# First two attention steps of a two-layer attention and expert kernel reordered, with fourteen products of zeros in between

## The edit

- On TensorE, step 0 makes its first query product ahead of the conditions of tiles 4 to 7, and step 1 makes its query products one by one between head transposes and scores, as the later steps do, where before all four followed the scores. The condition products of tiles 1 to 7 write other banks.
- Fourteen products of zeros are put on TensorE: five before and three after the first row transposes, six ahead of the conditions of tiles 4 to 7.
- The first query piece is loaded ahead of `x`, and the query norm's weights, the mask and the identity behind the last query piece.
- The root of tiles 1 to 7 is split in two (1 to 3, 4 to 7), and the splits of `wo` move into step 1, two of its four low parts to GpSimd.
- Of the eight gathers for the second layer's conditions, two stay in step 0 and six move to the last step, ahead of `root`.

```diff
         @block.sync
...
             sp.wait_ge(s_crow[0], 16)
-            sp.dma_start(xin[:, 1:T, :], x_v[:, 1:T, :]).then_inc(s_x[1], 16)
+            load_piece(2)
             sp.dma_start(cosT[:], c_cos).then_inc(s_tab[0], 16)
...
-            load_piece(2)
-            sp.dma_start(wa[:, 0:H, :].rearrange("p h d -> p (h d)"), row_to_all(qn_w)).then_inc(s_tab[1], 16)
-            sp.dma_start(mask[:], c_mask.bitcast(BF16)).then_inc(s_msk, 16)
-            sp.dma_start(identb[:], c_identb.bitcast(BF16)).then_inc(s_msk, 16)
+            sp.dma_start(xin[:, 1:T, :], x_v[:, 1:T, :]).then_inc(s_x[1], 16)
             for n in range(3, NPIECE + NWO):
                 sp.wait_ge(s_wst[n - 2], 16)
                 load_piece(n)
+                if n == NPIECE - 1:
+                    sp.dma_start(wa[:, 0:H, :].rearrange("p h d -> p (h d)"), row_to_all(qn_w)).then_inc(s_tab[1], 16)
+                    sp.dma_start(mask[:], c_mask.bitcast(BF16)).then_inc(s_msk, 16)
+                    sp.dma_start(identb[:], c_identb.bitcast(BF16)).then_inc(s_msk, 16)
...
         @block.tensor
...
+            def keep_clock(b, n):
+                zeros = x1[:, T, :].bitcast(BF16)
+                for _ in range(n):
+                    pe.matmul(b, zeros[:, 0:P], zeros, start=True, stop=True)
...
                 if t0:
                     pe.wait_ge(s_x[1], 16)
                     pe.wait_ge(s_wbd[0], 2 * BT)
                     cond0(1, T // 2)
+                if end:
+                    output(CUTS[0], CUTS[1], par)
+                if q:
+                    q_columns(0, 1)
+                if t0:
+                    pe.wait_ge(s_vc, 1)
+                    keep_clock(X3[:], 6)
                     pe.wait_ge(s_wbd[0], 3 * BT)
                     cond0(T // 2, T)
-                    pe.wait_ge(s_res, T)
-                if end:
-                    output(CUTS[0], CUTS[1], par)
-                if q and (wo or not mid):
-                    q_columns(0, 1)
                 if mid:
                     pe.wait_ge(s_qrot, 2 * t)
                     heads_T(3)
                     pe.wait_ge(s_trD, 2 * t - 1)
                     heads_T(4)
-                if q and (wo or not mid):
+                if q:
                     q_columns(1, 2)
                 if mid:
                     pe.wait_ge(s_trA, 3 * t)
                     pe.wait_ge(s_trD, 2 * t)
                     scores()
...
                 if q:
-                    if wo:
-                        next_rows_T()
-                    q_columns(0 if mid and not wo else 2, 4)
-                    if not wo:
-                        next_rows_T()
+                    next_rows_T()
+                    q_columns(2, 4)
+                if t0:
+                    pe.wait_ge(s_res, T)
...
+            keep_clock(X1[:], 5)
             rows_T(0)
+            keep_clock(X1[:], 3)
             step(0, 0, mid=False, wo=False, t0=True)
...
         @block.gpsimd
...
-            def step(t, par, q=True, mid=True, k=True, end=False):
+            def wo_low(i):
+                pool.wait_ge(s_wh, NPIECE + i + 1)
+                r = slice(4 * i, 4 * i + 4)
+                nc.gpsimd.tensor_tensor(wo_l[:, r, :], wo_raw[:, r, :], wo_h[:, r, :].bitcast(F32),
+                                        ALU.subtract).then_inc(s_wlp, 1)
+
+            def step(t, par, q=True, mid=True, k=True, low=False, end=False):
...
+                if low:
+                    wo_low(2)
+                    wo_low(3)
                 if end:
+                    for i in range(2, T):
+                        gather(1, i, s_crow1)
                     root(0, T - 2)
...
-            for t in range(4):
+            pool.wait_ge(s_ms, 2)
+            nc.gpsimd.tensor_tensor(rms[:, 1:4], rms[:, 1:4], mhalf[:, 1:4], ALU.pow).then_inc(s_rms, 1)
+            for t in range(2):
                 gather(1, t, s_crow1)
-            pool.wait_ge(s_ms, 2)
-            nc.gpsimd.tensor_tensor(rms[:, 1:T], rms[:, 1:T], mhalf[:, 1:T], ALU.pow).then_inc(s_rms, 1)
-            for t in range(4, T):
-                gather(1, t, s_crow1)
+            pool.wait_ge(s_ms, 3)
+            nc.gpsimd.tensor_tensor(rms[:, 4:T], rms[:, 4:T], mhalf[:, 4:T], ALU.pow).then_inc(s_rms, 1)
             step(0, 0, mid=False, k=False)
-            step(1, 1)
+            step(1, 1, low=True)
...
         @block.vector
...
                 if t0:
                     rows0(1, T // 2)
                     dve.wait_ge(s_crow[2], 16 * (T - T // 2))
                     place(0, wbd0, T // 2, T)
-                    piece_low(2)
-                    rows0(T // 2, T)
+                    dve.wait_ge(s_ssq, 4)
+                    V.tensor_scalar(rms[:, 1:4], ssq[:, 1:4], 1.0 / D, EPS, ALU.mult, ALU.add).then_inc(s_ms, 1)
                     piece_low(3)
-                    dve.wait_ge(s_ssq, T)
-                    V.tensor_scalar(rms[:, 1:T], ssq[:, 1:T], 1.0 / D, EPS, ALU.mult, ALU.add).then_inc(s_ms, 1)
-                    piece_low(4)
                     dve.wait_ge(s_rms, 2)
                 if q:
...
                 if t0:
+                    rows0(T // 2, T)
+                    piece_low(4)
+                    dve.wait_ge(s_ssq, T)
+                    V.tensor_scalar(rms[:, 4:T], ssq[:, 4:T], 1.0 / D, EPS, ALU.mult, ALU.add).then_inc(s_ms, 1)
+                    rows_low(t + 1, 1 - par)
                     piece_low(5)
                     dve.wait_ge(s_tab[1], 16)
                     tables(0, H)
+                if mid and not wo:
+                    piece_low(NPIECE)
...
-                    if not wo:
-                        piece_low(NPIECE + 2)
-                    if q and wo:
+                    if q:
                         rows_low(t + 1, 1 - par)
...
-                    if q and wo:
+                    if q:
                         q_mean()
...
-                    if not wo:
-                        piece_low(NPIECE + 3)
-                if q and not wo:
+                if t0:
                     q_mean()
-                    rows_low(t + 1, 1 - par)
...
+                if mid and not wo:
+                    piece_low(NPIECE + 1)
```

More of the change, by code:

```diff
@@ L255, in adaln_moe_program @@
         s_wl = sem("piece_low")
+        s_wlp = sem("output_piece_low_by_pool")
         s_c0 = sem("cond0_rows")
@@ L380, in adaln_moe_program, with cond_bank @@
         NTR = len(tr_bank)
+        def cond_bank(t):
+            if t == 0:
+                return qbanks[:, 0, 0:D]
+            return [X0, X1][(t - 1) // 2 % 2][:, (t - 1) % 2 * D:((t - 1) % 2 + 1) * D]
         FRONT = H // REP
@@ L510, in cond0 @@
                     if t >= 4:
-                        pe.wait_ge(s_res, t - 3)
-                    pe.matmul(qbanks[:, t % 4, 0:D], wbd0[:, t, :], xin[:, t, :],
+                        pe.wait_ge(s_res, (4, 3, 3, 5)[t - 4])
+                    pe.matmul(cond_bank(t), wbd0[:, t, :], xin[:, t, :],
                               start=True, stop=True).then_inc(s_c0, 1)
@@ L620, in q_columns, with next_rows_T @@
                         columns(qbanks[:, n, :], n + 2, par).then_inc(s_q, 1)
+                def next_rows_T():
+                    pe.wait_ge(s_kpost, t + 1)
+                    rows_T(t + 1)
                 if t0:
@@ L643, in step @@
                     scores()
-                def next_rows_T():
-                    pe.wait_ge(s_kpost, t + 1)
-                    rows_T(t + 1)
                 if q:
-                    if wo:
-                        next_rows_T()
-                    q_columns(0 if mid and not wo else 2, 4)
-                    if not wo:
-                        next_rows_T()
+                    next_rows_T()
+                    q_columns(2, 4)
+                if t0:
+                    pe.wait_ge(s_res, T)
                 if wo:
@@ L683, in _ @@
             pe.wait_ge(s_cst, 16 * 2)
+            pe.wait_ge(s_zero, 3)
+            keep_clock(X1[:], 5)
             rows_T(0)
+            keep_clock(X1[:], 3)
             step(0, 0, mid=False, wo=False, t0=True)
@@ L687, in _ @@
             step(1, 1, wo=False)
-            pe.wait_ge(s_wl, NPIECE + NWO)
+            pe.wait_ge(s_wl, NPIECE + NWO // 2)
+            pe.wait_ge(s_wlp, NWO // 2)
             with pe.Fori(1, T // 2) as i:
@@ L1041, in step @@
                 if t0:
+                    piece_high(3)
+                    piece_high(4)
                     squares0(1, T // 2)
-                    piece_high(3)
+                    piece_high(5)
                     squares0(T // 2, T)
-                    piece_high(4)
-                    piece_high(5)
+                if mid and not wo:
+                    piece_high(NPIECE)
+                    piece_high(NPIECE + 1)
                 if mid:
                     heads_copy(t, 3)
-                if q and (wo or not mid):
+                if mid and not wo:
+                    piece_high(NPIECE + 2)
+                    piece_high(NPIECE + 3)
+                if q:
```

(20 more changed lines are left out.)

## The computation

```python
def _cond(x, cond, weights):
    return jnp.einsum('bct,bcd->bdt', x, weights[cond])

def _L0_ffn_ref(x, ...):             # 256 features, 16 query heads, 4 key/value heads of 128
    h = rmsnorm(x, ln1_w)
    q, k, v = h @ wq, h @ wk, h @ wv
    q, k = rope(rmsnorm(q, qnorm_w)), rope(rmsnorm(k, knorm_w))
    attn = softmax(causal(q k^T / sqrt(128)))
    x1 = x + (attn v) @ wo
    t = rmsnorm(x1, ln2_w)
    # router, top 2 of 8 experts, silu(t wg) * (t wu) through wd, weighted
    return x1 + moe

x = x + _L0_ffn_ref(_cond(x, itok_B_1_198, L0_cond_weights), ...)
x = x + _L1_ffn_ref(_cond(x, itok_B_0_7, L1_cond_weights), ...)
```

## Where the time went without the edit

| | before |
|---|---|
| median of 3 runs | 449.82 us (448.4 to 453.12) |
| the profiled execution's own time | 452.19 us |
| span of the profile | 449.4 us |
| TensorE matmul busy | 399.4 us (89%) |
| VectorE / ScalarE / GpSimd busy | 282.3 (63%) / 196.6 (44%) / 203.6 us (45%) |
| mean granted TensorE clock | 0.97 |

### Its profile

One profiled execution on the slowest core, in us unless ns is written; L12 is line 12 of the kernel. 1 busy time (PEld: TensorE's weight loads), 2 busy tenths in 40 slices (PEclk: granted clock), 3 DMA queues, 4 the chain that ended last, 5 costly groups with the idle time before them and its releaser, 6 DMA issues.

```text
span 449.4 us, 7679 instructions
## 1 busy us (share of the span) xinstructions
PE 399.4 (89%) x2587; PEld 322.5 (72%) x2587; DVE 282.3 (63%) x684; ACT 196.6 (44%) x499; POOL 203.6 (45%) x221
## 2 busy tenths in 40 slices
PE   1585779999999999879899999998999999999836
PEld 0464558898988888766788888675777777777624
DVE  2577886777878778873665555696444444444416
ACT  3366243544544354365424335654444444444510
POOL 4685131312122131255455552137777777777510
PEclk9969889999999999989999999999999999999968
DMA  5981000000000007306997000202233333333259
GB/s 177 305 240 23 2 1 0 1 1 0 0 0 0 0 0 192 91 2 184 226 254 157 1 1 0 72 24 82 95 106 105 98 101 107 103 105 98 82 193 297
DMA packets 36714, 39.65 MB, mean 88 GB/s; under 512 B 5345, under 2 KB 31889, under 8 KB 36561
## 3 DMA queue, kind: packets, MB, share of 16 engines
q1 hardware_dynamic: 31521, 26.72, 21.1%
q0 software_dynamic: 5024, 12.59, 8.8%
q10 hardware_dynamic: 144, 0.00, 0.0%
HBM read 31.05 MB, written 8.26 MB: 87 GB/s over the span
## 4 chain that ended last, share of the span: by engine, by line
PE 74%; DVE 8%; DMA 6%; POOL 5%; issue 3%; ACT 3%; SPq 1%; DVEq 0%; POOLq 0%; ACTq 0%
PE qbanks L820 13%; PE bank L839 9%; PE bank L503 7%; PE bank L505 7%; PE bank L504 7%; PE qbanks L503 5%; PE qbanks L505 5%; PE qbanks L504 5%; PE bank L533 3%; POOL crows L1256 2%; PE qbanks L810 2%; PE bank L829 2%; DMA back<-expert_rows 2%; PE bank L543 2%; PE bank L553 2%
## 5 line engine op out<-in xcount | busy, mean ns | idle before, releaser
L820 PE MATMUL qbanks<-w,xT 128*128 x188 | 63.6, 461 | 1.0 <-ACT xT L1168 1.0
L1372 POOL DMA_INDIRECT expert_rows<-yb,sidx x47 | 46.4, 987 | 19.2 <-issue 10.7
L1364 POOL DMA_INDIRECT xg<-feature_rows,gidx x47 | 45.8, 975 | 14.2 <-issue 13.0
L839 PE MATMUL bank<-w_s,aT 88*128 x188 | 48.5, 379 | 1.4 <-DVE aT L1757 1.4
L1763 DVE TENSOR_TENSOR prod<-h,qbanks 128x176 f32<-128x176 f32 x47 | 15.8, 337 | 52.1 <-ACT h L1176 52.1
L839 PEld LDWEIGHTS bank<-w_s,aT 88*128 88x128 f32 x188 | 35.4, 189 | 14.1 <-issue 1.9
L1317 POOL TENSOR_TENSOR qk<-qk,rot 128x512 f32<-128x512 f32 x16 | 20.6, 1287 | 49.8 <-DVE rot L1461 49.8
L820 PEld LDWEIGHTS qbanks<-w,xT 128*128 128x128 f32 x188 | 32.0, 190 | 11.3 <-issue 1.4
L503 PE MATMUL bank<-wo_h,oT_h 128*128 128x256 f32 x128 | 36.8, 288 | 0.7 <-DVE oT_l L1602 0.7
L505 PE MATMUL bank<-wo_h,oT_l 128*128 128x256 f32 x128 | 35.8, 280 | 0.0
L504 PE MATMUL bank<-wo_l,oT_h 128*128 128x256 f32 x128 | 35.7, 279 | 0.0
(11 more groups left out here) (241 smaller groups left out, 1091.2 us busy)
## 6 DMA issues: line engine op xcount, KB each, us to landing
w<-in_L_ffn_w_routed SPq DMA_DIRECT2D x4, 1408.0 KB
back<-expert_rows SPq DMA_DIRECT2D x7, 512.0 KB, 6.6
w_s<-in_L_ffn_w_routed SPq DMA_DIRECT2D x2, 1408.0 KB
wqkv<-in_L_ffn_wq SPq DMA_DIRECT2D x4, 512.0 KB, 6.8
wo_raw<-in_L_ffn_wo SPq DMA_DIRECT2D x4, 512.0 KB, 4.3
wa<-in_L_ffn_qnorm_w SPq DMA_DIRECT2D x1, 1024.0 KB, 10.1
wg_s<-in_L_ffn_wg SPq DMA_DIRECT2D x2, 512.0 KB, 5.6
wu_s<-in_L_ffn_wu SPq DMA_DIRECT2D x2, 512.0 KB, 6.7
```

What stands on the lines that cost most here:

```text
L820: last = pe.matmul(qbanks[:, 2 + i % 2, 0:2 * HID], xT[i % 2][:, k, :], w13[:, k, bass.ds(e, 1), :].rearrange("p a n -> p (a n)"), start=k ...
L839: last = pe.matmul(down_bank[i % 2][:, 0:D], aT[i % 2][0:HC, k, :], w2_s[0:HC, k, bass.ds(e, 1), :].rearrange("p a n -> p (a n)"), start=k ...
L1364: nc.gpsimd.indirect_dma_start(xg[i % RING][:], None, feat[:, :], bass.IndirectOffsetOnAxis(ap=gidx[:, i:i + 1].bitcast(U32), axis=0),).th ...
L1372: nc.gpsimd.indirect_dma_start(yrows[:, :], bass.IndirectOffsetOnAxis(ap=sidx[:, i:i + 1].bitcast(U32), axis=0), yb[i % RING][:], None,).t ...
```

## A guess before measuring

The prediction took a chain through every engine in turn, with TensorE waiting, as the bound in the first two steps, and VectorE's in-order wait in the last: 449.8 - 3.5 + 7.4 = 453.7 us; predicted 453.5 us, range 448.5 to 457.5.

## On the chip

Slower: a run takes 0.93% more time than it did.

The changed kernel takes 453.97 us (median of 4 runs, 453.93 to 454.11) against 449.85 us for the kernel before (448.40 to 453.12): a ratio of 1.0093, 95% interval 1.0066 to 1.0120. It is 0.9% slower. Its profiled execution took 453.95 us, with a span of 451.4 us.

What follows compares the result with a forecast made beforehand.

Steps and rivals of the forecast that it cites:

- The term of the last step: Last step: six gathers ahead of the root delay scaled rows, softmax, values and features by 7.4 us.
- The step that failed in the small: Last step, kernel before: VectorE's scaled rows at 184.84 us had waited for the root begun at 183.15 us.
- The gain of the first two steps: First two attention steps: shorter waits and moved query products make step 2 start 3.5 us earlier.
- step 0's query root: Step 0, GpSimd: moving the gathers out of the way starts this root 1 to 2 us earlier than 36.89 us.
- a subtraction moved there: End of step 1, VectorE: the subtraction moved there costs back 1.2 us.
- the largest term: Step 1: two query products moved ahead of the scores give back 3.3 us between turned probabilities and values.
- A slower clock on the moved products: Step 1: slower clock after TensorE's idle stretches doubles its moved products, the gain vanishes, 7.4 us stay: 457 us.
- The products of zeros: TensorE: they fit in waits and only serve the clock, which can add or cost about 1 us.
- The sum: Whole kernel: 449.8 - 3.5 + 7.4 = 453.7 us, about 0.9% more, most likely within 1% on the slow side.

Runs made afterwards that it cites:

- the last two experiments: The kernel before with six gathers moved behind the last step's root, ratio 0.9990; the changed kernel with its six gathers back in step 0, ratio 0.9990.

## Looking back

### Why the prediction was right, and which of its steps were not

**The main cause.** The changed kernel is 0.9% slower because six gathers of the second layer's condition rows now stand ahead of a root on GpSimd's list in the last attention step. Each holds GpSimd 0.94 to 1.01 us with 0.30 us to the next, so the root of the mean squares, ready to start at 178.1 us, starts at 185.5 us. VectorE's scaled rows wait 6.97 us for it, and the softmax of the last tile waits behind them. With the two swapped, the root first and the gathers behind it, the changed kernel took 447.77 us, 0.7% less than the kernel before (ratio 0.9929, 0.9905 to 0.9953). With the gathers alone moved ahead of the root, in the kernel before, the wait was 6.99 us and the kernel 1.1% slower. In the kernel before, the gathers ahead of the root and the gathers behind it gave ratios of 1.0113 and 0.9990, 5.5 us apart (3.2 to 7.9 us by the intervals). That is the cause taken away and the cause put in by itself.

The Trainium skill says in PSUM — Partial Sum Buffer, section "Engine vs sequencer instructions", that the queues of ScalarE, VectorE and GpSimd are strictly first in, first out. The trace agrees: scores that TensorE had finished at 181.5 us were turned by VectorE only at 188.5 us, after the scaled rows that stood ahead of them. In DMA: Bandwidth & Descriptors, section "SWDGE vs HWDGE vs iDMA", it says that GpSimd itself computes the descriptors of a DMA that it issues. The trace agrees so far that each gather holds GpSimd for 0.94 to 1.01 us; what it does in that time no run here shows.

**The term of the last step: right, a little too large.** The prediction priced the six gathers' delay at 7.4 us, with no slack behind it. Measured are 6.97 us of waiting. The step that failed in the small: it took the scaled rows to have waited for the root in the kernel before. They had not. The root ended there at 184.49 us, while VectorE was in a copy, and the scaled rows began as that copy ran out, at 184.84 us; so the root had 0.35 us to spare, and that comes off. VectorE's timeline before:

```profile
184.23 0.69 DVE L1468 COPY qT<-bank 128x512 f32<-128x512 f32 x1 [1.16 <-PE bank L533]
```

From the scaled rows to the end the traces of the kernel before and of the changed kernel take 264.6 and 264.5 us, so nothing behind swallowed the delay.

**The gain of the first two steps: size right, reason only in part.** The prediction expected 3.5 us at the start of step 2. With the root first the kernel is 0.71% faster than before (0.47 to 0.95%), which is 3.2 us of 450 us (2.1 to 4.3). Between one trace of each of these two kernels step 2 began 3.25 us earlier (57.26 instead of 60.51 us), and terms of about the expected sizes stand in it: step 0's query root started 1.9 us earlier, the stretch from the scores to the values fell from 10.34 to 7.08 us, and the one from the values to step 2 grew by 1.3 us, where the prediction had put 1.2 us for a subtraction moved there. One term it left out: the scores came 0.6 us later after the first query transposes.

The step that failed is the reason for the largest term. Before, the probabilities were turned at 54.3 us and the values began at 57.6 us, and the prediction put these 3.3 us down to step 1's four query products, of which two now run ahead of the scores. But TensorE was done with the products, and with the transposes of the next tile's rows behind them, at 55.84 us, and then stood for 1.77 us. What ended just ahead of the values, and what they wait for in the kernel's text, was the low part of the next rows on VectorE, which ended at 57.51 us:

```profile
55.46 0.38 PE L526 MATMUL bank<-ident,hn 128*128 128x128 f32 x2
...
56.90 0.61 DVE L1474 SCALAR_TENSOR_TENSOR hT_l<-bank,lnw,hT_h 128x128 fp32r<-128x128 f32 x2 [0.17 <-ACT hT_h L998]
```

The change also moved the row transposes ahead of the last two products and this low part ahead of the probabilities' sum. In the changed kernel with only the interleaving undone (the four products behind the scores, that low part behind the turned probabilities) the values began 0.6 us after the probabilities, not 3.3 us, and the stretch from the scores to the values grew by 0.9 us. And ahead of the scores the two moved products have a price: in the changed kernel, where TensorE's granted clock was 0.50 there, the scores came 6.50 us after the first query transposes, against 4.78 us without these products; in the trace with the gathers back in step 0, where the clock stayed at 1.00, they came after 4.90 us. A slower clock on the moved products was the prediction's own way to lose the gain; it came, and the scores came 1.6 us later for it. By the timed runs undoing the interleaving cost 2.8 us (0.5 to 5.1 us), but from the first transposes to step 2 the traces show 17.81 us without it and 17.82 us with it. So how much of the 3.2 us is the interleaving's stays open, and that the sum came out is in part luck.

**Where the gain comes from** is known only so far: neither the gathers' leaving step 0 by itself, with the gathers behind the root (ratio 0.9990, 0.9959 to 1.0021) nor the reordering by itself with the gathers still in step 0 (0.9990, 0.9961 to 1.0018) is worth a measurable time, and both together are worth 3.2 us. With the reordering and the gathers in step 0, the query mean was ready at 34.83 us and its root started at 35.61 us, behind the last gather; in the changed kernel it started with the mean. That fits a shared limit, where one delay hides the other, but 0.8 us is not 3.2 us, and the rest was not traced to single waits. Nor is a plain sum excluded, as each of the two intervals leaves room for a gain of up to 1.8 us. Single traces do not separate them: the last step's scaled rows began at 180.44 us with the gathers' leaving alone, at 181.51 us with the reordering alone and at 181.45 us with both, against 184.84 us before.

**The products of zeros.** The prediction let them add or cost about 1 us. Without them the key products of step 0 went 0.46 us apart instead of 0.25 us, and the kernel had a ratio of 1.0085 (1.0056 to 1.0115) against 1.0093 (1.0066 to 1.0120) with them. No effect shows, and 1 us either way is within what these intervals allow.

**The sum.** Forecast were 453.5 us, and 453.97 us was measured. A gain and a loss, each larger than 3 us, nearly cancel: the prediction had -3.5 us and +7.4 us, and by the timed runs with the root first they are -3.2 us and +7.4 us.

### What to carry to other kernels

Work that is "off the critical path" must be placed by the list of the engine that issues it: behind an instruction for which another engine waits, not ahead of it. Six gathers cost 7 us in front of a root and nothing that could be measured right behind it. And a wait that a reordering closes is worth its length only if what filled it delays nothing in its new place: the 3.3 us between probabilities and values closed, but step 1 from its first query transposes to step 2 became only 1.3 us shorter (19.14 to 17.82 us). Measure the stretch from one fixed event to the next, not the one gap, and look at what ended just before the gap did.

### What was not expected of the hardware

The first steps differ from one trace to another by more than some of the edits are worth. The changed kernel and the one with root and gathers swapped have the same instructions up to the last step, but ScalarE split the next query pieces as they landed from 18.08 us in one trace and from 19.49 us in the other, ScalarE's timeline, changed kernel first:

```profile
18.08 2.21 ACT L990 ACTIVATE wqkv_h<-wqkv 128x1024 fp32r<-128x1024 f32 x2 [0.40 <-DMA wqkv<-in_L_ffn_wq]
```
```profile
19.49 2.18 ACT L990 ACTIVATE wqkv_h<-wqkv 128x1024 fp32r<-128x1024 f32 x2 [1.18 <-DMA wqkv<-in_L_ffn_wq]
```

Step 2 began at 55.65 and 57.26 us, and the difference stayed: the scaled rows' mean squares came at 177.53 and 179.12 us. In the kernel before the mean squares came at 182.52 us. So the 5.0 us by which two single traces seemed to show the first steps faster held only 3.2 us of gain; the kernel before itself ran from 447.94 to 453.88 us beside the last two experiments.

TensorE's clock fell in the last step's wait, and that cost nothing. The windows of the changed kernel, 180 to 196 us (busy us of each engine, then the granted clock):

```profile
180.00:187.00 7.00, 1.39 (x33) 0.91 (x33) 0.08 (x1) 0.00 (x0) 5.65 (x6) 0.68 0.07 17
187.00:192.50 5.50, 5.17 (x24) 5.17 (x25) 4.66 (x12) 1.81 (x7) 0.00 (x0) 0.50 0.00 0
192.50:196.00 3.50, 1.92 (x33) 1.75 (x36) 3.47 (x11) 1.50 (x6) 1.41 (x2) 0.97 0.00 0
```

After 5.85 us without work TensorE ran at a granted clock of 0.50, the lower of its two levels, until about 192.5 us, and its output products took 0.41 us instead of 0.28 us; but the values behind them waited for VectorE in either kernel, and began 8.4 us after the scaled rows with the wait and 8.5 us with the root first.
